# A mixture-of-experts layer: gates made inside the expert stage, second product turned, weights loaded a stage earlier

## The edit

`top_gates`, `experts` and the separate `statistics` stage of layer 1 are replaced by one stage, `l1_experts`. Its weights and the gate bias are loaded during the attention. VectorE makes the gates in a shorter chain (`match_replace` takes the maximum out) while TensorE runs first products up to eleven units ahead of the second ones. For each chunk TensorE turns the gates (after the first product of unit 8k+5), ScalarE copies them to SBUF, a DMA stores them to DRAM, and a second DMA spreads the eight rows of 512 gates over the 128 partitions. GpSimd multiplies the hidden values by the gates; the second product is one 128x512 product that accumulates over the eight experts in PSUM. The result is copied by ScalarE, turned back by TensorE and added to X by VectorE, which then takes the chunk's statistics. Loops are unrolled. In the diff the body of `experts` and of `top_gates`, both removed, is left out.

```diff
-def experts(pr, name, ne, width, glu, nb=None):
...
+def l1_experts(pr):
     nc, d = pr.nc, pr.d
+    NE = 8
+    ROWS = NE + 1
+    HID, GATED, AHEAD = 12, 3, 11
+    UNITS = NC * NE
+    m1 = pr.m1
+    pr.stage.extend((m1.stored, m1.spread0))
     with ExitStack() as ctx:
+        w1, b1, w2, b2, gt = m1.w1, m1.b1, m1.w2, m1.b2, m1.gt
+        gb = [m1.gb0, pr.sb(ctx, "gates_by_unit1", [P, NE, CW])]
+        st = Statistics(pr, ctx, pr.X)
+        hid = pr.sb(ctx, "hidden", [P, HID, CW])
+        hidg = pr.sb(ctx, "hidden_gated", [P, GATED, CW])
+        yt = pr.sb(ctx, "y_turned", [P, 2, CW])
+        prob, left, best = (pr.sb(ctx, n, [P, NT, NE]) for n in ("gate_prob", "gate_left", "gate_best"))
+        gm, gsum, grec = (pr.sb(ctx, n, [P, NT]) for n in ("gate_max", "gate_sum", "gate_rec"))
+        gs = pr.sb(ctx, "gates_of_tile", [P, NT, ROWS])
...
+        spread = [m1.spread0, pr.sem(ctx, "gates_spread1")]
...
+        def h_ps(n):
+            return pr.ps[:, n % 4]
+        def y_ps(k):
+            return pr.ps[:, 4 + k % 2]
+        back_ps = pr.ps[:, 6]
+        turn_ps = pr.ps[0:ROWS, 7]
         with nc.Block() as block:
             @block.sync
             def _(sp):
+                for k in range(NC):
+                    sp.wait_ge(gates_kept, k + 1)
+                    sp.dma_start(pr.gates_dram[0:NE, k * CW:(k + 1) * CW], gt[0:NE, k * CW:(k + 1) * CW])\
+                        .then_inc(m1.stored, 16)
+                    sp.wait_ge(m1.stored, (k + 1) * 16)
+                    if k >= 2:
+                        sp.wait_ge(gated, (k - 1) * NE)
+                    sp.dma_start(gb[k % 2][:], pr.gates_dram[0:NE, k * CW:(k + 1) * CW].unsqueeze(0)
+                                 .broadcast_to([P, NE, CW])).then_inc(spread[k % 2], 16)
             @block.gpsimd
             def _(pool):
+                for n in range(UNITS):
+                    k = n // NE
+                    pool.wait_ge(spread[k % 2], (k // 2 + 1) * 16)
+                    pool.wait_ge(gelu_done, n + 1)
+                    if n >= GATED:
+                        pool.wait_ge(y_part, n - GATED + 1)
+                    pool.tensor_tensor(hidg[:, n % GATED], hid[:, n % HID], gb[k % 2][:, n % NE], ALU.mult)\
+                        .then_inc(gated, 1)
             @block.vector
             def _(v):
+                def add(k):
+                    v.wait_ge(y_back, k + 1)
+                    x = pr.X[:, k * CH:(k + 1) * CH, :]
+                    v.tensor_tensor(x, x, back_ps.rearrange("p (t d) -> p t d", d=D), ALU.add).then_inc(x_added, 1)
+                def probabilities():
+                    c = Chain(v, gate_steps)
+                    lg = pr.logits[:, :, 0:NE]
+                    v.memset(gs[:], 1.0).then_inc(gates_ready, 1)
+                    c.link(v.tensor_tensor(prob[:], lg, pr.m1_bias[:].unsqueeze(1).broadcast_to([P, NT, NE]), ALU.add))
+                    c.link(v.reduce_max(gm[:], prob[:], AX))
+                    v.tensor_tensor(prob[:], prob[:], bc(gm[:], NE), ALU.subtract).then_inc(gate_shifted, 1)
+                    c.link(v.memset(best[:], -1.0))
+                    v.wait_ge(gate_exped, 1)
+                    c.link(v.reduce_sum(gsum[:], prob[:], AX))
+                    c.link(v.reciprocal(grec[:], gsum[:]))
+                    c.link(v.tensor_tensor(prob[:], prob[:], bc(grec[:], NE), ALU.mult))
+                    c.link(v.reduce_max(best[:, :, 0], prob[:], AX))
+                    v.wait_ge(gates_ready, 1)
+                    return c
+                def choose(c, tiles):
+                    for t in tiles:
+                        c.step(v.match_replace(left[:, t], best[:, t], prob[:, t], 0.0))
+                    c.wait()
+                    s = slice(tiles[0], tiles[-1] + 1)
+                    v.tensor_tensor(gs[:, s, 0:NE], prob[:, s], left[:, s], ALU.subtract).then_inc(gates_ready, 1)
+                c = probabilities()
+                choose(c, range(CH))
+                choose(c, range(CH, NT))
+                st.prepare(v)
+                for k in range(NC):
+                    add(k)
+                    v.wait_ge(x_added, k + 1)
+                    st.take(v, k)
+                    st.aggregate(v, k)
+                st.finish(v)
             @block.scalar
             def _(act):
+                act.wait_ge(gate_shifted, 1)
+                nc.scalar.activation(prob[:], prob[:], ACT.Exp).then_inc(gate_exped, 1)
                 nc.scalar.preload_act_table(ACT.Gelu)
+                def keep_gates(k):
+                    act.wait_ge(gates_turned, k + 1)
+                    nc.scalar.activation(gt[:, k * CW:(k + 1) * CW], turn_ps, ACT.Copy).then_inc(gates_kept, 1)
+                def keep(k):
+                    act.wait_ge(y_sum, k + 1)
+                    if k >= 2:
+                        act.wait_ge(y_back, k - 1)
+                    nc.scalar.activation(yt[:, k % 2], y_ps(k), ACT.Copy).then_inc(y_kept, 1)
+                for n in range(UNITS):
+                    act.wait_ge(h_sum, n + 1)
+                    if n >= HID:
+                        act.wait_ge(gated, n - HID + 1)
+                    nc.scalar.activation(hid[:, n % HID], h_ps(n), ACT.Gelu, bias=b1[:, n % NE, 0:1])\
+                        .then_inc(gelu_done, 1)
+                    if n % NE == 3:
+                        keep_gates(n // NE)
+                    if n >= AHEAD and (n - AHEAD) % NE == 2 and n - AHEAD > NE:
+                        keep((n - AHEAD) // NE - 1)
+                for k in range((UNITS - 1 - AHEAD - 2) // NE, NC):
+                    keep(k)
+                nc.scalar.preload_act_table(ACT.Sqrt)
+                st.root(nc.scalar)
             @block.tensor
             def _(pe):
+                def first(n):
+                    if n >= 4:
+                        pe.wait_ge(gelu_done, n - 3)
+                    pe.matmul(h_ps(n), w1[:, n % NE], pr.xt[:, n // NE * CW:(n // NE + 1) * CW], start=True, stop=True)\
+                        .then_inc(h_sum, 1)
+                def second(n):
+                    k = n // NE
+                    pe.wait_ge(gated, n + 1)
+                    if n % NE == 0 and k >= 2:
+                        pe.wait_ge(y_kept, k - 1)
+                    pe.matmul(y_ps(k), w2[:, n % NE], hidg[:, n % GATED], start=n % NE == 0, stop=False)\
+                        .then_inc(y_part, 1)
+                def sum_biases(k):
+                    pe.wait_ge(gates_kept, k + 1)
+                    pe.matmul(y_ps(k), b2[:], gt[:, k * CW:(k + 1) * CW], start=False, stop=True).then_inc(y_sum, 1)
+                def turn_back(k):
+                    pe.wait_ge(y_kept, k + 1)
+                    if k:
+                        pe.wait_ge(x_added, k)
                     for t in range(CH):
+                        mm = pe.transpose(back_ps[:, t * P:(t + 1) * P], yt[:, k % 2, t * P:(t + 1) * P], pr.idf[:])
+                    mm.then_inc(y_back, 1)
+                def turn_gates(k):
+                    pe.wait_ge(gates_ready, 2 if k == 0 else 3)
+                    if k:
+                        pe.wait_ge(gates_kept, k)
                     for t in range(CH):
+                        mm = pe.transpose(turn_ps[:, t * P:(t + 1) * P], gs[:, k * CH + t], pr.idf[:])
+                    mm.then_inc(gates_turned, 1)
+                def ahead(n):
+                    first(n)
+                    if n % NE == 5:
+                        turn_gates(n // NE)
+                for n in range(AHEAD):
+                    ahead(n)
+                for n in range(UNITS):
+                    if n + AHEAD < UNITS:
+                        ahead(n + AHEAD)
+                    second(n)
+                    if n % NE == NE - 1:
+                        sum_biases(n // NE)
+                    if n % NE == 4 and n > NE:
+                        turn_back(n // NE - 1)
+                turn_back(NC - 1)
...
 def l1_attention(pr):
...
                 for dst, src in ((wq, "l1_wq"), (wk, "l1_wk"), (wo, "l1_wo"), (wroute, "l1_wg"), (mask, "mask_causal")):
                     sp.dma_start(dst[:], d[src]).then_inc(loaded, 16)
+                sp.dma_start(pr.m1_bias[:], d["l1_bg"].broadcast_to([P, 8])).then_inc(experts_loaded, 16)
+                pr.m1.load(sp, d, experts_loaded)
+                sp.wait_ge(experts_loaded, 80)
...
-def top_gates(pr, ne, top, total, bias=None, fill=None):
...
-        l1_attention(pr)
-        pr.end()
-        top_gates(pr, 8, 1, False, "l1_bg")
-        pr.end()
-        experts(pr, "m1", 8, 128, False, 9)
-        pr.end()
-        statistics(pr)
-        pr.end()
+        with ExitStack() as layer:
+            pr.m1 = ExpertWeights(pr, layer, "m1", 8, 1, 9)
+            pr.m1_bias = pr.sb(layer, "m1_gate_bias", [P, 8])
+            l1_attention(pr)
+            pr.end()
+            l1_experts(pr)
+            pr.end()
```

(140 more changed lines are left out.)

## What the kernel has to compute

```python
def _L1_ffn_ref(x, Wg, bg, W1, b1, W2, b2):
    x_flat = x.reshape(N * T, d)
    logits = x_flat @ Wg + bg
    probs = jax.nn.softmax(logits, axis=-1)
    assignments = jnp.argmax(probs, axis=-1)
    h = jnp.einsum('nd,edh->neh', x_flat, W1) + b1[None]
    h = jax.nn.gelu(h, approximate=False)
    eo = jnp.einsum('neh,ehd->ned', h, W2) + b2[None]
    selected = jnp.take_along_axis(eo, assignments[:, None, None], axis=1)[:, 0, :]
    w = jnp.take_along_axis(probs, assignments[:, None], axis=1)
    return (w * selected).reshape(N, T, d)
...
xn = _layernorm(x)
x = x + _L1_attn_ref(xn, ...) + _L1_ffn_ref(xn, ...)
xn = _layernorm(x)
```

## The kernel as it stood

| | |
|---|---|
| time, median of 3 runs | 2902.41 us (2900.74 to 2905.03) |
| profiled execution | 2902.32 us, span 2900.6 us |
| busy over the span | TensorE (PE) 82%, VectorE (DVE) 62%, GpSimd (POOL) 46%, ScalarE (ACT) 34% |
| mean granted clock of TensorE | 0.917 |
| 1283 to 1300 us (gates, weights) | PE busy 0.00, DVE 7.53 us, granted clock 0.50 |
| 1300 to 1436 us (expert units) | PE busy 130.36 us, DVE 72.05, ACT 53.01, POOL 10.10, granted clock 0.96 |
| 1436 to 1451 us (statistics) | PE busy 0.00, DVE 10.74 us, granted clock 0.50 |

### Its profile

How to read it: one execution, slowest core, us unless ns; L and a number is a source line. 1 busy time by engine, 2 the same in 40 slices (tenths; PEclk the granted TensorE clock), 3 DMA queues, 4 the chain that set the end, 5 groups by cost and what they waited for, 6 DMA issues and landing times. The chain is left out here.

```text
span 2900.6 us, 54348 instructions
## 1 busy us (share of the span) xinstructions
PE 2367.8 (82%) x15865; PEld 1376.3 (47%) x15865; DVE 1805.6 (62%) x4465; ACT 998.8 (34%) x1741; POOL 1320.7 (46%) x1823
## 2 busy tenths in 40 slices
PE   3585999998999982769778889999956769999666
PEld 1253434434344331546556664444434447777435
DVE  5896766667667665445666662333358868888551
ACT  2221444444444440224322222222222225555322
POOL 3546788888888861000011113434425434444331
PEclk9796999999999995889889999999978869999879
DMA  1250111111111107000013004354212224444330
GB/s 64 66 124 27 43 43 46 39 46 45 40 46 42 42 34 196 12 15 1 1 71 55 1 1 97 67 109 73 36 30 71 68 95 150 152 149 150 122 105 29
DMA packets 117295, 188.81 MB, mean 65 GB/s; under 512 B 13571, under 2 KB 41275, under 8 KB 116695
## 3 DMA queue, kind: packets, MB, share of 16 engines
q1 hardware_dynamic: 110590, 177.00, 21.2%
q10 hardware_dynamic: 6624, 10.82, 1.3%
HBM read 131.04 MB, written 56.74 MB: 65 GB/s over the span
## 5 line engine op out<-in xcount | busy, mean ns | idle before, releaser
L797 POOL TENSOR_SCALAR one_hot<-places,slot 128x256 bf16<-128x256 f32 x512 | 461.9, 927 | 13.4 <-POOL slot L794 13.4
L885 DVE CUSTOM_DVE_ANT_0 masked_scores<-banks,band_mask 128x384 bf16<-128x384 f32 (+1 forms) x512 | 253.7, 523 | 194.6 <-PE banks L992 149.9
L1733 DVE SCALAR_TENSOR_TENSOR hidden<-banks,m_b,gelu 128x512 f32<-128x512 f32 x120 | 90.0, 750 | 218.3 <-ACT gelu L1774 218.3
L1774 ACT ACTIVATE gelu<-banks,m_b 128x512 f32<-128x512 f32 x136 | 93.5, 687 | 265.3 <-PE banks L1790 265.3
L3097 ACT ACTIVATE p_windowed<-banks 128x512 f32<-128x512 f32 (+1 forms) x256 | 145.9, 571 | 101.4 <-PE banks L3167 84.4
L1049 PE MATMUL banks<-p_local,v_banded 128*32 128x384 f32 (+2 forms) x1280 | 176.6, 406 | 0.0
L3021 POOL TENSOR_SCALAR_AFFINE_SELECT p_windowed<-p_windowed 128x512 f32<-128x512 f32 x128 | 81.5, 637 | 207.0 <-ACT p_windowed L3097 207.0
L992 PE MATMUL banks<-k_stack,q_stack 72*128 72x384 bf16 (+1 forms) x512 | 143.9, 322 | 26.1 <-DVE q_stack L903 26.0
L890 DVE TENSOR_REDUCE maxima<-banks 128x2 f32<-128x512 f32 x256 | 158.7, 681 | 0.3 <-PE banks L999 0.2
L940 ACT ACTIVATE p_local<-banks 128x768 f32<-128x768 f32 x128 | 96.9, 808 | 164.6 <-PE banks L1032 164.6
L1719 POOL TENSOR_TENSOR hidden_gated<-hidden,m_gates_by_unit 128x512 f32<-128x512 f32 x60 | 76.0, 1267 | 155.3 <-DVE hidden L1733 150.1
(11 more groups left out here) (448 smaller groups left out, 5670.1 us busy)
## 6 DMA issues: line engine op xcount, KB each, us to landing
head_sums<-sums SPq DMA_DIRECT2D x128, 256.0 KB, 2.0
q_stack<-q_parts SPq DMA_DIRECT2D x128, 144.0 KB
k_stack<-k_parts SPq DMA_DIRECT2D x128, 144.0 KB
m_gates_by_unit<-turned_gates SPq DMA_DIRECT2D x4, 3840.0 KB, 25.1
gates_by_unit<-turned_gates SPq DMA_DIRECT2D x4, 3840.0 KB, 25.3
value_sums<-head_sums SPq DMA_DIRECT2D x40, 256.0 KB, 4.8
inverses<-inverse_denominators ACTq DMA_DIRECT2D x40, 256.0 KB, 5.2
q_linear<-q_parts SPq DMA_DIRECT2D x64, 144.0 KB
```

What stands on the lines that cost most here:

```text
L797: ins = pool.tensor_scalar(hot[u][:, t], places[:], slot8[:, t:t + 1], None, ALU.is_equal)
L885: v.tensor_tensor_reduce(out=seen[:, t, lo:hi], in0=query_ps(G_LOC[t])[:, lo:hi], in1=mask[:, lo:hi], scale=1.0, scalar=LOW, op0=ALU.add, ...
```

## Timing with the edit

Slower: a run takes 1.4% more time than it did.

The changed kernel takes 2943.86 us (median of 4 runs, 2940.8 to 2951.44) where the kernel before takes 2901.57 beside it: a ratio of 1.0143, 95% interval 1.0126 to 1.016. It is slower by 42 us. The spans of the two profiled executions differ by 40.0 us (2940.6 and 2900.6), and 39.7 of it has come about by the start of the next stage. The attention ahead of the new stage ends 1.3 us later than before (VectorE's last operation there starts at 1282.34 us, and at 1281.02 before); the rest lies in the new stage.

What follows compares the result with a forecast made beforehand. TensorE, full between waits at both ends, would now idle 6 to 7 us a chunk for the gates' spread. The stage's 34, 147, 18, 10 and 8 make 217 us against 168, 49 slower: 2950 us, range 2932 to 2966.

Steps and rivals of the forecast that it cites:

- The sum: New stage: 34 us to chunk 1's transpose, 147 for six periods, 18 last spread, 10 GpSimd products, 8 tail: 217 against 168.
- The tail: After the last product: statistics over all of X, filling most of the time to 1451.2 us, go off the path.
- The head: Before the products, 1283.0 to 1300.8 us: TensorE's wait for the gate chain and the weights goes off the path.
- The 10 us: Both ends of the stage: taking the opening wait and the closing statistics off the path alone would give about 10 us.
- the good outcome: New stage: the spread lands in under 7 us, TensorE never waits, 2892 us; chance of faster 0.09.
- The strongest way to the other side: Gate spread: lands in under 7 us, half the size with little else moving; TensorE never waits, 2892 us; faster 0.09.

## Afterwards

### Why the prediction was right

The main cause of the 42 us is that the gates of a chunk are turned, stored and spread over the partitions only six units before they are needed: the way through DRAM takes 18 us and TensorE has work for 12, so it idles 5.3 to 5.9 us in front of chunks 1 to 6 and 8.9 in front of the last, and its granted clock falls to 0.50 (1.2 GHz) each time. With the gates turned one chunk earlier, and each spread issued once the one before it had landed, the kernel took 2885.76 us: 58 us less than the changed kernel and 0.9939 (0.992 to 0.9958) of the kernel before. So the late gates cost 58 us, the rest of the change brings 16, and the 42 are what is left.

Point by point:

- The new stage was predicted to be bound by TensorE at 15.7 us a chunk where nothing waits, the same as with the unturned second product. With the gates one chunk earlier it measured 15.86.
- The spread of 2,048 KB was estimated at about 14 us from the profile's 25.1 us for 3,840 KB and 2.0 for 256 KB. It measured 14.0. The page DMA: Bandwidth & Descriptors of the Trainium skill, section "Anatomy of one DMA — SWDGE (gpsimd) path", gives 2.0 us plus bytes over 436 GB/s for a DMA issued by GpSimd; for this spread that is an estimate of 6.8 us. With the 2.7 us ahead of the spread and the 1.3 of GpSimd's product behind it that would have come to 10.8, less than TensorE's 12 us of work, and nothing would have waited. These spreads are issued by SyncE, from DRAM to SBUF in rows of 2 KB, and moved 168 to 177 GB/s; which of the differences makes them slower no run shows. The measurement decides.
- From the transpose to the second product that needs it, 18.5 us were predicted and 18.1 measured; TensorE's idle time, 6 to 7 a chunk predicted, was 5.3 to 5.9.
- Of the period from transpose to transpose, 22.5 us at full clock and 24.5 with the clock falling were predicted; from the transpose of chunk 1 at 1314.25 us to that of chunk 7 at 1456.74 six took 142.5, 23.7 each. The granted clock was 0.50 at the end of each gap and behind it, and the four products there took 5.4 to 5.8 us in place of 3.4. So a gap costs more than its idle time: 142.5 us less six times 15.86 is 7.9 a chunk, of which some 5.6 are idle and 2.2 slow products.
- TensorE's waits for GpSimd were 54.7 us in the changed kernel, 12.3 of them for the first spread, and 10.2 with the gates one chunk earlier, all of it the first spread.
- The sum was 217 us for the stage (34 to the transpose of chunk 1, 147, and 36 behind the last one). From 1283.0 us on it measured 207.9 (31.2, 142.5 and 34.2). Each term was 3 to 9 per cent long, and so 49 us slower was forecast for 42.
- What the change brings apart from the late gates was put at 10 us and is 16 to 18, the gain on the kernel before with the gates one chunk earlier (16 by the times, 18 by the start of the next stage). The tail is as thought: the statistics leave the path, and from the last second product to the next stage it is 6.6 us instead of 18.3. The head brings 6.5 us more. The first second product starts no earlier (1309.3 us of the span, 1308.6 before), since the first spread is exposed, but twelve first products are done by then instead of two, and with the gates one chunk earlier the second products then took 117.8 us from the first to the last where they took 124.3. The 10 us, and with them the 2892 us of the good outcome, left that out; the sum of 217, which adds up the new stage by itself, did not need it.
- The strongest way to the other side, a spread that lands in under 7 us, was the right rival. With half the bytes spread for chunks 2 to 7 (four of the eight experts are then multiplied with gates of another chunk) these spreads landed in 7.8 to 8.8 us, and the kernel took 2901.88 us, 0.999 (0.9976 to 1.0005) of the kernel before.

Gates turned two units earlier, in place of eight, were nearly enough: the kernel took 2896.13 us, 0.9979 (0.9965 to 0.9994) of the kernel before, at 16.8 us a chunk. How much of the loss the fallen clock makes by itself was read from the trace and not tested with a kernel of its own.

### What to carry to other kernels

When an operand takes a way round (transpose, copy, store, spread), add up its latency and compare it with the work that its consumer's engine has, in program order, between the producer's place and the first use; here 18 us against 12, though the DMA engines were busy for only 0.35 of the stage. Put the producer so far ahead that it never stands behind the wait for the round before, or the latency is paid once a round in series: 23.7 us a chunk here, and 16.8 with the same 18 us of latency where the transpose stood just ahead of that wait. A lead that a loop gives to one operand (eleven first products) does not give it to another whose production is tied into the same loop at a late place.

### What the runs showed of the hardware

The spreads ran at 168 to 177 GB/s with no other large DMA under way, less than half of the 395 GB/s that the next stage's weight loads reach in the same trace (the last figure of the row):

```profile
1495.00:1500.00 5.00, 0.00 (x0) 0.00 (x0) 0.29 (x2) 0.00 (x0) 0.00 (x0) 0.50 1.00 395
```

So bytes count: 14.0 us to landing for 2,048 KB and 7.8 to 8.8 for 1,024. TensorE's granted clock fell to 0.50 in each gap of the changed kernel (5.3 to 12.3 us), and also in the gap in front of the last chunk with the gates two units earlier (4.3 us) and with half the spread (3.7 us). It stayed at 1.00 through the gaps of 0.5 to 1.5 us in the kernel with the gates two units earlier.
